# The second attention layer written out in beats, with fp32r score stacks of 50 rows

## The chip, the cores and the metric

One core of a Trainium2 chip runs the whole program. The metric is the device time of one launch in microseconds (us). The kernel before ran three times; the profile shows one further execution.

## The reference

Two layers, each attention over a context and then a mixture of experts, with a norm ahead of each and the result added to x. The part that the change touches is the second layer's attention and the head of its router:

```python
q = layernorm(x) @ Wq + bq              # 4 batches, 512 rows, width 256
k, v = ctx @ Wk + bk, ctx @ Wv + bv     # 16 heads of 16
attn = softmax(q @ k.T * 16 ** -0.5)    # per batch and head, 512 x 512
x = x + (attn @ v) @ Wout + bout
xt = layernorm(x)                       # rows for the router and the experts
logits = xt @ gate_w.T                  # 15 experts, 3 per row
```

The scores go into an exponential, so their products are built from split numbers: a high part, and one or two remainders.

## The kernel before

The program runs in blocks, one behind the other, and no engine enters a block before all have left the last: `layer0` (L923), `experts0` (L1678), then for the second layer `project` (L235), `attend` (L448), `route1` (L1924), `experts1` (L2172) and `combine` (L1897). Inside a block every engine has its own list of instructions, written out by hand, and waits on semaphores.

`project` makes the values of all four batches first (PE L398 and L400, copied by ACT L362), then all key units, then all query units. A unit is 128 columns of the product by 512 rows of a batch (`Split.product`, L189). Each is split in three bf16 parts (L203, L211, L216, L220) and stored to DRAM (L228). Meanwhile DVE adds the gathered results of the first layer's experts into x (L1893), POOL gathers them (L1882).

`attend` takes 16 groups of four heads. For each it loads two stacks of 96 rows (L444), six products of split parts laid one below the other, `QS` and `KS`. The row maxima of the scores come first: 16 matmuls of 512 columns (L534), each reduced by DVE (L682). The maxima are turned (L542), negated, split, and go by DMA (L495) as two more rows into `QS`, so that the scores (L553, now 98 rows, transposed) come out with the maximum taken off. ACT takes the exponential of two banks at once (L659). The value product (L565) runs with four heads side by side, 32 columns each, in plain fp32, and has a row of ones that gives the sums. The inverse sums are brought back over the columns by L577, L695, L647, L586 and multiplied in at L700. Maxima run two groups ahead of scores, values one group behind.

`route1` begins with the output projection (L793), adds it to x (L2102), norm, transposes and logits (L2009, L1998). Meanwhile SP loads the small matrices, W1 (L1967), and when the projection has read the attention result, W2 into its place (L1970). Then come the routing chain on DVE, the first shared product (L2024), the scaling of W2 on ACT (L2088), the transposed weights of the rows (L2054, L2091), and the rest of the shared expert (L2036 to L2040). POOL scatters the rows (L1985).

The first layer, `layer0`, is already written as one block in beats, and matters here as an example. In a beat PE does two maxima matmuls of one head pair (L1074), then 15 beats behind two scores (L1096), then half a key tile of values (L1109); DVE reduces both maxima in one instruction (L1557), ACT takes two exponentials (L1431). PSUM tiles for maxima and for all side work come from a ring of two (`Ring`, L887). Side work (projections, transposes, norm) stands at written beats. Its heads have 4 columns, so its stacks have 26 rows, in strips of 32.

Of the kernel before, what the change touches and what calls it, by code (L numbers as in the profile page):

```python
# [100 lines left out]
class Norm:  # L101

    def __init__(self, sb, sem, name):
        self.stats, self.mv, self.dev = sb(f"st{name}", [P, NT, 6]), sb(f"mv{name}", [P, NT, 2]), sb(f"dev{name}", [P, NT])
        self.var_ready, self.dev_done, self.done = sem(f"var_ready{name}"), sem(f"dev_done{name}"), sem(f"done{name}")

def norm_stats(dve, link, ln, src, b):  # L110
    for t in range(b * TPB, (b + 1) * TPB):
        ins = dve.bn_stats(ln.stats[:, t, :], src[:, t, :])
    link(ins)
    for t in range(b * TPB, (b + 1) * TPB):
        ins = dve.bn_aggr(ln.mv[:, t, :], ln.stats[:, t, :])
    ins.then_inc(ln.var_ready, 1)

def norm_root(act, env, ln, b):
    act.wait_ge(ln.var_ready, b + 1)  # L120
    ts = slice(b * TPB, (b + 1) * TPB)
    act.activation(ln.dev[:, ts], ln.mv[:, ts, 1], ACT.Sqrt, bias=env.eps[:, :]).then_inc(ln.dev_done, 1)

def norm_apply(dve, link, ln, src, dst, b):
    dve.wait_ge(ln.dev_done, b + 1)
    ts = slice(b * TPB, (b + 1) * TPB)
    link(dve.reciprocal(ln.dev[:, ts], ln.dev[:, ts]))
    for t in range(b * TPB, (b + 1) * TPB):
        dve.tensor_scalar(dst[:, t, :], src[:, t, :], ln.mv[:, t, 0:1], ln.dev[:, t:t + 1],  # L130
                          ALU.subtract, ALU.mult).then_inc(ln.done, 1)

def setup(nc, env):

    with ExitStack() as ctx:
        sb, ps, sem = scope(nc, ctx)
        const0 = sem("su_const0")
        block = ctx.enter_context(nc.Block())

        @block.gpsimd
        def _(pool):
            pool.memset(env.zeros[:, :], 0.0)
            for m in (env.ident, env.sums):
                pool.memset(m[:, :], 0.0)
            pool.memset(env.ones[:, :], 1.0)
            pool.memset(env.eps[:, :], EPS)
            pool.memset(env.before[:, :], 1.0)
            pool.memset(env.earlier[:, :, :], 1.0).then_inc(const0, 1)
            pool.wait_ge(const0, 1)  # L150

            pool.affine_select(out=env.ident[:, :], in_=env.ident[:, :], compare_op=ALU.not_equal, fill=1.0,
                               base=0, pattern=[[-1, P]], channel_multiplier=1)

            pool.affine_select(out=env.sums[:, :], in_=env.sums[:, :], compare_op=ALU.not_equal, fill=1.0,
                               base=-HP, pattern=[[-VW, GH]], channel_multiplier=1)

            pool.affine_select(out=env.before[:, :], in_=env.before[:, :], compare_op=ALU.is_gt, fill=0.0,
                               base=0, pattern=[[1, P]], channel_multiplier=-1)

            pool.affine_select(out=env.earlier[:, :, :], in_=env.earlier[:, :, :], compare_op=ALU.is_gt,
                               fill=0.0, base=0, pattern=[[1, E1], [-1, E1]], channel_multiplier=0)
            pool.iota(env.iota[:, :], [[1, TILES1]], base=0, channel_multiplier=0,
                      allow_small_or_imprecise_dtypes=True)

def fill_slots(pool, env, n):

# [10 lines left out]
class Split:  # L179
# [9 lines left out]
    def product(self, pe, i, src):  # L189
        w, half, b = self.units[i]  # L190
        if i >= 2:
            pe.wait_ge(self.r1_done, i - 1)
# [2278 lines left out]
```

## Time and profile before

| | us |
|---|---|
| three runs | 1477.6, 1491.9, 1495.0 |
| median | 1491.94 |
| the profiled execution, its own time | 1496.19 |
| its span, first to last instruction | 1494.5 |

| engine | busy us | share |
|---|---|---|
| PE | 1242.5 | 83% |
| weight loads | 786.7 | 53% |
| DVE | 750.6 | 50% |
| ACT | 540.1 | 36% |
| POOL | 391.1 | 26% |

### The profile page before, as it was taken

The page shows a single profiled execution, that of the slowest core. Times are in us where ns is not written, and L with a number is a line of the kernel's source. Part 1 is how long each engine was busy: PE and PEld are TensorE (multiplying, and loading weights), DVE is VectorE, ACT ScalarE, POOL GpSimd, SP SyncE. Part 2 cuts the span into 40 slices and gives each one's busy share as a digit, 9 for nine tenths or more (in the row PEclk, how much of TensorE's full clock was granted, in tenths as well). Part 3 has the DMA queues.
Part 4 walks back from the last instruction along what each step waited for, and adds up shares of the span by engine and source line. Part 5 has one row for each costly group of instructions (what it writes and reads, how often), then busy time and mean ns, then how long its engine had stood idle before and what let it go on. Part 6 is the DMA issues. An engine that isn't in the chain of part 4 may idle for free. (4 is left out here: it accounts for less than half of the span.)

```text
span 1494.5 us, 20591 instructions
## 1 busy us (share of the span) xinstructions
PE 1242.5 (83%) x6458; PEld 786.7 (53%) x6459; DVE 750.6 (50%) x1532; ACT 540.1 (36%) x1067; POOL 391.1 (26%) x435
## 2 busy tenths in 40 slices
PE   4799993599999999979568999988859989999900
PEld 2333442599999999945222333336825545555500
DVE  5576622356655556430858888852361124444423
ACT  1285450344543344301334666662140113332200
POOL 3153355223332223040600000000017301111156
PEclk7596655699999999965777999998779999999955
DMA  3460100231333222040441211204702312222134
GB/s 96 169 261 28 45 27 35 104 104 61 121 121 104 88 72 77 18 152 0 141 148 43 65 53 56 64 9 116 245 18 104 154 36 81 82 83 84 64 100 132
DMA packets 95101, 132.93 MB, mean 89 GB/s; under 512 B 19723, under 2 KB 74353, under 8 KB 94903
## 3 DMA queue, kind: packets, MB, share of 16 engines
q1 hardware_dynamic: 80694, 90.09, 19.0%
q0 software_dynamic: 14336, 41.94, 8.2%
q8 instruction: 40, 0.66, 0.2%
q14 instruction: 31, 0.25, 0.1%
HBM read 86.72 MB, written 45.61 MB: 89 GB/s over the span
## 5 line engine op out<-in xcount | busy, mean ns | idle before, releaser
L682 DVE TENSOR_REDUCE M<-S 128x1 f32<-128x512 f32 x256 | 166.3, 686 | 38.0 <-PE S L534 36.1
L659 ACT ACTIVATE PT<-S 128x1024 f32<-128x1024 f32 x128 | 130.9, 1025 | 71.7 <-PE S L553 71.6
L2245 PE MATMUL H<-W,XST 128*128 x248 | 122.2, 616 | 2.1 <-issue 0.9
L1845 DVE TENSOR_TENSOR HTm0l<-HFm,HTm0h 128x320 fp32r<-128x320 f32 x128 | 121.8, 951 | 1.0
L534 PE MATMUL S<-KS,QS 96*128 96x512 bf16 x256 | 105.7, 416 | 19.9 <-PEq L240 10.6
L870 POOL TENSOR_TENSOR w12l<-stage,w12h 128x1024 fp32r<-128x1024 f32 x28 | 67.9, 2426 | 202.3 <-ACT w12h L864 202.2
L1851 DVE TENSOR_TENSOR HFm<-Um,SGm 128x320 f32<-128x320 f32 x128 | 62.3, 487 | 81.0 <-ACT SGm L1814 80.6
L1814 ACT ACTIVATE SGm<-Gm 128x320 f32<-128x320 f32 x128 | 55.9, 437 | 119.1 <-PE Um L1772 118.2
L1785 PE MATMUL Ym<-w3h,HTm0h 128*128 128x256 f32 x320 | 93.4, 292 | 0.0
L1557 DVE TENSOR_REDUCE M<-S 128x2 f32<-128x1024 f32 x64 | 77.0, 1222 | 30.0 <-PE S L1074 29.5
L1785 PE MATMUL Ym<-w3h,HTm0l 128*128 128x256 f32 x320 | 90.5, 283 | 0.0
L1785 PE MATMUL Ym<-w3l,HTm0h 128*128 128x256 f32 x320 | 90.5, 283 | 0.0
L2223 POOL DMA_DIRECT2D ys<-YS x62 | 33.5, 541 | 213.9 <-DVE YS L2339 213.9
L1772 PE MATMUL Gm<-XSTm0h,w12h 128*128 128x320 f32 x256 | 82.3, 321 | 8.0 <-DVE HFm L1851 6.9
L534 PEld LDWEIGHTS S<-KS,QS 96*128 96x128 bf16 x256 | 25.8, 101 | 111.8 <-DVE M L682 89.4
L2326 DVE TENSOR_TENSOR HB<-H,B 128x512 f32<-128x512 f32 x62 | 42.9, 692 | 81.4 <-PE H L2245 81.4
L1431 ACT ACTIVATE PT<-S 128x512 f32<-128x512 f32 x128 | 69.4, 594 | 38.4 <-PE S L1096 38.1
L553 PE MATMUL S<-QS,KS 98*128 98x512 bf16 x256 | 78.0, 389 | 4.5 <-DMA QS<-NM 3.0
L1772 PE MATMUL Gm<-XSTm0l,w12h 128*128 128x320 f32 x256 | 79.8, 312 | 0.0
L1772 PE MATMUL Gm<-XSTm0h,w12l 128*128 128x320 f32 x256 | 79.7, 311 | 0.0
L1772 PE MATMUL Um<-XSTm0h,w12h 128*128 128x320 f32 x256 | 79.7, 311 | 0.0
L1772 PE MATMUL Um<-XSTm0h,w12l 128*128 128x320 f32 x256 | 79.6, 311 | 0.0
(278 smaller groups left out, 2650.9 us busy)
## 6 DMA issues: line engine op xcount, KB each, us to landing
stage<-in_W12T SPq DMA_DIRECT2D x32, 512.0 KB, 6.1
xs<-zeros POOLq DMA_DIRECT2D x25, 512.0 KB, 5.3
stage<-in_W3T SPq DMA_DIRECT2D x16, 512.0 KB, 3.9
XS<-xs SPq DMA_DIRECT2D x62, 128.0 KB, 2.0
ys<-YS POOLq DMA_DIRECT2D x62, 128.0 KB, 2.0
W<-in_fc1T SPq DMA_DIRECT2D x2, 3840.0 KB, 21.4
QS<-scrq SPq DMA_DIRECT2D x96, 64.0 KB, 2.2
KS<-scrk SPq DMA_DIRECT2D x96, 64.0 KB, 2.2
```

The costliest lines, as they stand in the source:

```text
L534: pe.matmul(S1[:, q % 2, :], QS[0:ROWS, slot, h, q * P:(q + 1) * P], KS[0:ROWS, slot, h, :], start=True, stop=True).then_inc(s1_ready, 1)
L553: m = pe.matmul(S2[:, u, j, :], KS[0:ROWS + SHIFT, slot, h, kt * P:(kt + 1) * P], QS[0:ROWS + SHIFT, slot, h, :], start=True, stop=True)
L659: act.activation(PT[:, c % 2, h, 2 * u:2 * u + 2, :], S2[:, u, :, :], ACT.Exp, scale=lay.scale).then_inc(exp_done, 1)
L682: dve.tensor_reduce(M[:, c % 2, h * TPB + q:h * TPB + q + 1], S1[:, q % 2, :], AX.X, ALU.max).then_inc(max_done, 1)
L870: pool.tensor_tensor(ew.part(1, s, c), ew.stage[:, c % STAGES, :], ew.part(0, s, c).bitcast(F32), ALU.subtract).then_inc(ew.low_done, 1)
L1431: act.activation(PT[:, at % SLICES, h + j, :], S2[:, j, :], ACT.Exp, scale=(D / H0) ** -0.5).then_inc(exp_done, 1)
L1557: dve.tensor_reduce(M[:, n % 3, at:at + TPB + 1:TPB], out[:, :, :], AX.X, ALU.max).then_inc(S1.done(("max", c)), 1)
L1772: m = pe.matmul(bank[:, c % 2, 0:HALF], ew.w12[a][s][:, k, f:f + P], XST[b][:, k, half * HALF:(half + 1) * HALF], start=(k == 0 and (a, b) ...
L1785: m = pe.matmul(Y[:, (s * NTE + i) % 2, 0:D], HT[a][:, j, i * P:(i + 1) * P], ew.w3[b][s][:, j, :], start=(j == 0 and (a, b) == PASSES[0]) ...
L1845: dve.tensor_tensor(HT[1][:, j, at], HF[:, c % HFS, :], HT[0][:, j, at].bitcast(F32), ALU.subtract).then_inc(h_done, 1)
L1851: dve.tensor_tensor(HF[:, c % HFS, :], U[:, c % 2, 0:HALF], SG[:, c % 2, :], ALU.mult).then_inc(hf_done, 1)
L2245: m = pe.matmul(H[:, c % 2, :], XST[:, c % 2, k, :], W1[:, k, bass.ds(e, 1), :], start=(k == 0), stop=(k == KD - 1))
```

## The change

`project`, `attend` and the head of `route1` are replaced for the second layer by one block, `layer1`, built like `layer0`. The first layer is not touched (the removed classes and functions served the second layer alone).

- 128 beats (16 groups of 8), each with two maxima matmuls, two scores 14 beats behind, and, in every second beat, the four value matmuls of a whole key tile. Beats from -10 on hold the first batch's projections.
- Queries and keys are split in two parts of type fp32r (in place of three of bf16), three products in place of six: 48 rows for maxima, 50 for scores. Two heads lie at rows 0 and 64.
- The projections of batch b, its norm, output projection, second norm, transposes and logits are side work at written beats. The sums are read from the turned value product (a transpose of 4 x 128 columns), so the spreading of the inverse goes away. The root is a power on POOL in place of ACT's square root. Value and output biases are added on DVE and POOL.
- The exponential covers 512 columns an instruction, the maximum 1,024.
- `route1` starts at the routing chain. W2 has its own memory and is loaded right behind W1.

```diff
+E_HEADS = 16
+LEAD1 = 14
+TERMS1 = {"q": (0, 0, 1), "k": (0, 1, 0)}
+NC1 = BEATS1 * NG1
+SH1 = HP * 3
...
+def layer1(nc, env, ins, ex):
...
+        parts = sb("parts1", [P, PARTS1, 2, SEQ], F32R)
+        QS, KS = (sb(f"{n}1", [P, SLOTS1, 2, SEQ], F32R) for n in ("QS", "KS"))
...
+        S1 = Ring(sem, "s1l", [ps(f"S1{i}1", [P, 2, SEQ]) for i in range(2)])
+        S2, PV, MISC = ps("S21", [P, 2, SEQ]), ps("PV1", [P, SEQ]), ps("MISC1", [P, SEQ])
...
+        unit_t = [-9, -8, -3, -2]
+        for b in range(1, BATCH):
+            for w, h, t in (("k", 0, 32 * b - 27), ("k", 1, 32 * b - 25), ("q", 0, 32 * b - 17), ("q", 1, 32 * b - 15)):
...
+        def ends(b):
+            return 32 * b + 37 + LA
...
+            found += [("v", b) for b in range(BATCH) if t == (-7 if b == 0 else 32 * b - 4)]
+            found += [("xnt", b) for b in range(BATCH) if t == (-4 if b == 0 else 32 * b - 18)]
+                found += [(n, b) for n, d in (("ont", 1), ("out", 3), ("xft", 6), ("router", 8)) if t == e + d]
...
+            def maxima(c):
...
+                    at = slice(64 * j, 64 * j + SH1)
+                    m = pe.matmul(out[:, j, :], QS[at, n % SLOTS1, hp, q * P:(q + 1) * P], KS[at, n % SLOTS1, hp, :],
...
+            def scores(s):
...
+                    at = slice(64 * j, 64 * j + SH1 + SHIFT)
+                    wait(pe, exp_done, 2 * s + j - 1)
...
+            def values(n, kt):
...
+                for h in range(GH):
+                    m = pe.matmul(PV[VW * h:VW * (h + 1), :], VA[:, b % 2, kt, GH * g + h, :],
+                                  PT[:, (4 * n + kt) % SLICES, h, :], start=(kt == 0), stop=(kt == TPB - 1))
...
+            for t in range(T0, T_END):
+                s = t - LA
+                if 0 <= t < NC1:
+                    maxima(t)
+                if t % BEATS1 == 1 and 1 <= t // BEATS1 <= NG1:
+                    turn_max(t // BEATS1 - 1)
+                if 0 <= s < NC1:
+                    scores(s)
+                if s >= 3 and (s - 3) % 2 == 0 and (s - 3) // 2 < TPB * NG1:
+                    values(*divmod((s - 3) // 2, TPB))
+                if s >= 13 and (s - 13) % BEATS1 == 0 and (s - 13) // BEATS1 < NG1:
+                    turn_out((s - 13) // BEATS1)
+                for name, b in tasks(t):
+                    side[name](b)
...
+            dve.memset(VA[:, :, :, :, :], 1.0).then_inc(va_ones, 1)
+            dve.memset(KS[32:64, :, :, :].bitcast(F32), 1.0)
+            dve.memset(KS[96:128, :, :, :].bitcast(F32), 1.0)
+            dve.memset(QS[32:64, :, :, :].bitcast(F32), 0.0)
+            dve.memset(QS[96:128, :, :, :].bitcast(F32), 0.0).then_inc(kones, 1)
...
-            sp.wait_ge(wo_ready, NT)
...
-            out_projection(pe, env, lay, pw, wo_ready, x_done)
...
-            pick(dve, link, env, w, E1, K1, lgp[:, :, :], False)
+            pick(dve, link, env, w, E1, K1, env.lg[:, :, :], False)
```

## Rows read from the trace of the kernel before

**Rows 1.** Stages: start:end and length, busy us per engine, granted clock, DMA.

```profile
core 0: us, PE busy (x) PEld busy (x) DVE busy (x) ACT busy (x) POOL busy (x), PEclk, DMA share, GB/s
648.60:704.00 55.40, 50.39 (x96) 26.76 (x96) 10.56 (x9) 8.40 (x60) 17.61 (x18) 0.50 0.29 91
704.00:775.20 71.20, 41.99 (x97) 19.10 (x97) 44.73 (x108) 26.33 (x49) 23.73 (x18) 0.76 0.42 130
...
801.30:1028.40 227.10, 211.01 (x1198) 74.57 (x1198) 161.03 (x270) 147.37 (x175) 8.60 (x14) 0.97 0.17 47
1028.40:1082.50 54.10, 49.98 (x224) 45.00 (x224) 19.24 (x68) 8.22 (x14) 3.66 (x4) 0.78 0.78 249
1082.50:1120.70 38.20, 21.59 (x56) 10.02 (x55) 23.43 (x102) 18.59 (x40) 5.81 (x6) 0.78 0.05 17
```

**Rows 2.** Groups of 801.3 to 1028.4: busy us, mean ns, idle before and releaser.

```profile
L682 DVE TENSOR_REDUCE M<-S 128x1 f32<-128x512 f32 x223 | 144.9, 686 | 31.5 <-PE S L534 31.0
L659 ACT ACTIVATE PT<-S 128x1024 f32<-128x1024 f32 x128 | 130.9, 1025 | 71.7 <-PE S L553 71.6
...
L565 PE MATMUL PV<-PT,VG 128*32 128x512 f32 x512 | 68.4, 610 | 4.8 <-ACT OSB L640 4.8
```

**Rows 3.** Timeline of the first layer's beats: start us, length us, engine, line.

```profile
95.10 0.39 PE L1074 MATMUL S<-KS,QS 32*128 32x512 bf16 x2
95.11 0.39 PE L1096 MATMUL S<-QS,KS 32*128 32x512 bf16 x2
95.43 0.64 PE L1109 MATMUL PV<-PT,VA 128*32 128x256 f32 x8
95.64 4.81 DVE L1557 TENSOR_REDUCE M<-S 128x2 f32<-128x1024 f32 x4
98.18 2.16 ACT L1431 ACTIVATE PT<-S 128x512 f32<-128x512 f32 x4 [0.39 <-PE S L1096]
98.73 0.39 PE L1074 MATMUL S<-KS,QS 32*128 32x512 bf16 x2
```

**Rows 4.** Timeline of the second layer's attention, a whole tile of values.

```profile
863.70 1.07 PE L565 MATMUL PV<-PT,VG 128*32 128x512 f32 x8
864.69 0.09 PEld L534 LDWEIGHTS S<-KS,QS 96*128 96x128 bf16 x1 [0.84 <-DVE M L682]
```

**Rows 5.** Line L1785 alone, an fp32r weight load: duration ns min/median/max.

```profile
L1785 PEld LDWEIGHTS Ym<-w3h,HTm0h x320: 187/192/193, 312.0 to 643.0; 128*128 128x128 f32 x160
```

**Rows 6.** Timeline rows of PE: transposes, router, fp32 products of 512 columns.

```profile
124.27 1.97 PE L1148 MATMUL S<-ident,XF 128*128 128x128 f32 x8
...
1065.89 3.44 PE L1998 MATMUL lgp<-gate,XFT 128*128 128x15 f32 x16
...
1132.66 14.00 PE L2024 MATMUL pg<-XFT,s 128*128 128x512 f32 x32
```

**Rows 7.** Stretches of the first layer, L1074 alone; x counts its matmuls.

```profile
71.40:180.00 108.60, 23.29 (x98) 4.81 (x98) 0.75 0.30 115
82.00:118.00 36.00, 7.54 (x40) 1.79 (x38) 1.00 0.55 219
```

**Rows 8.** Stretches of the first layer, all engines, as in rows 1.

```profile
126.00:132.50 6.50, 6.10 (x60) 3.31 (x58) 3.65 (x9) 3.56 (x6) 2.83 (x5) 0.98 0.01 3
...
157.00:180.50 23.50, 22.40 (x132) 10.19 (x130) 14.67 (x35) 10.63 (x21) 9.55 (x13) 0.50 0.00 1
```

**Rows 9.** Timeline rows of DVE: a norm behind its root, and a memset.

```profile
8.33 1.38 DVE L1513 TENSOR_SCALAR XN<-X,mv,rs 128x256 f32<-128x256 f32 x4 [1.46 <-POOL rs L1268]
...
650.35 6.88 DVE L327 MEMSET VA<- 128x8192 f32 x1 [6.30 <-issue]
```

**Rows 10.** A stretch of the load of W1: us, clock, DMA share, GB/s.

```profile
1042.00:1048.00 6.00, 1.00 1.05 387
```

**Rows 11.** Timeline row of POOL, released by the last small load.

```profile
1040.29 3.66 POOL L1981 TENSOR_SCALAR s<-s,smul 128x256 f32<-128x256 f32 x4 [36.35 <-DMA s<-in_s_fc2T]
```

**Rows 12.** Groups of 1082.5 to 1215.9, columns as in rows 2.

```profile
L1985 POOL DMA_INDIRECT xs<-B,slot x48 | 46.4, 966 | 83.7 <-DVEq L2149 69.4 <-issue 14.3
...
L2088 ACT ACTIVATE ON<-ON,mult 128x256 f32<-128x256 f32 x30 | 12.1, 494 | 0.0
```

More of the change, by code:

```diff
@@ L98, in carve @@
     return sb
[L101 to L116, printed above, removed]
@@ L119, in norm_root @@
[L119 to L131, printed above, removed]
@@ L134, in setup @@
[L134 to L164, printed above, removed]
@@ L2063, in _ @@
         def _(act):
-            for b in range(BATCH):
-                norm_root(act, env, ln1, b)
-            for n in range(TPB * KD):
-                t4, k = divmod(n, KD)
-                act.wait_ge(tp_ready, n + 1)
-                act.copy(XFT[:, k, t4 * SEQ:(t4 + 1) * SEQ], pg[:, n % 2, :]).then_inc(xft_done, 1)
             act.wait_ge(lg_sub, 1)
@@ L2401, in program @@
         env.xs1, env.ys1 = dram("xs1", [TILES1 * P, D]), dram("ys1", [TILES1 * P, D])
-        for lay in (lay0, lay1):
-            lay.scr = {w: dram(f"scr{w}{lay.name}", [3, lay.groups, GH * HP, SEQ], BF16) for w in "qk"}
+        env.scr1 = {w: dram(f"scr{w}1", [2, BATCH * E_HEADS // GH, GH * HP, SEQ]) for w in "qk"}
         ex0 = Slots(K0, env.ys0, env.slot0, env.wt0, 0)
         ex1 = Slots(K1, env.ys1, env.slot1, env.wt1, NT * K0)
-        def attention(sb, sem, lay, experts=None):
-            env.ON = sb(f"ON{lay.name}", [P, lay.groups, SEQ])
-            env.wo_zero, env.wo_loaded = sem(f"wo_zero{lay.name}"), sem(f"wo_loaded{lay.name}")
-            with ExitStack() as values:
-                vsb, _, vsem = scope(nc, values)
-                env.stacks = Stacks(vsb, vsem, lay, BATCH * lay.halves * (1 if experts else 2))
-                env.VA = vsb(f"VA{lay.name}", [P, lay.groups, TPB, GH * VW])
-                if lay is lay0:
-                    env.zeros = vsb("zeros", [P, ZROWS * D // P])
-                    setup(nc, env)
-                project(nc, env, ins, lay, experts)
-                attend(nc, env, ins, lay)
         with ExitStack() as first:
@@ L2427, in program @@
             sb, _, sem = scope(nc, second)
-            attention(sb, sem, lay1, ex0)
+            env.XF, env.XFT, env.lg = sb("XF1", [P, NT, D]), sb("XFT1", [P, KD, TOK]), sb("logits1", [P, NT, E1])
+            layer1(nc, env, ins, ex0)
             env.W1 = sb("W1", [P, KD, E1, 2 * FF1])
```

975 lines of the change are left out of this document (428 added, 547 removed).

## The prediction

> **What bounds the kernel now.** I read the stage table first, then the groups of the attention stage, then single beats.
> The stage table [rows 1] cuts the second layer's attention into pieces that follow one another: value products 648.6 to 704.0, key and query products to 775.2, maxima of two groups alone to 801.3, the sixteen head groups to 1028.4, output projection, norm and router logits to 1082.5, then to 1120.7 the routing chain, after which TensorE runs the shared expert without a gap. 648.6 to 1120.7 is 472.1 us. The reader is to see that PE is 50.4 busy in 55.4 us in the first row at a granted clock of 0.50, the 1.2 GHz level, and 211.0 in 227.1 us in the row from 801.3 at 0.97. In that row DVE has 161.0 and ACT 147.4: PE leads.
> The groups [rows 2] say what a head group costs there: 16 reductions of 686 ns, 8 exponentials of 1025 ns, 16 score matmuls of one pass, 16 value matmuls, over 227.1/16 = 14.2 us a group.
>
> **The model for the new order.** The first layer of this same kernel is already written in beats: two maxima, two scores, half a key tile of values. Its timeline [rows 3] shows what a beat is: at 95.10 two maxima start together, the two scores with them at 95.11 because their row strips differ, half a tile of values at 95.43. The maxima three beats on start at 98.73, 1.21 us a beat. Four reductions in a row take 4.81 us (1.20 each), four exponentials 2.16 us (0.54 each). I use 1.25.
> The new layer has 128 such beats, with three differences: 48 to 50 rows a head in 64-row strips (maxima and scores of a beat no longer run four at a time), weights and data fp32r, and the values of a whole key tile in every second beat.
> A whole tile of values holds PE from 863.70 to the next maxima at 864.69, 0.99 us [rows 4]. The scores have two banks, so score j waits for exponential j of the beat before. Two beats, walked through on PE from the second score of a value beat: 0.32 (score and change to values, 95.11 to 95.43), values 0.99, maxima 0.23, next score. That is 1.54 us; 0.39 to its end and about 0.1 to ACT give 2.0; two exponentials 1.08; 0.07 back to PE. Sum about 3.15 us for two beats, 1.58 a beat. ACT works 2.16 of that and DVE 2.40, so neither is the bound; each waits on PE. The fp32r weights take 192 ns to load where bf16 takes 90 [rows 4, 5]; the scores' loads stand behind their wait, so up to 0.1 us more a score on the path: 1.58 to 1.68. I take 1.60. The upper neighbour is this; the lower one is 1.25, where the values hide as the halves do.
> The Trainium skill (TensorE: Matmul & The Clock Gate, Weight-path perf modes) says that fast weight load serves types other than FP32; it does not say on which side fp32r stands. Were fp32r served too, the sum would be 2 us less for the middle stretch, at 1.58.
>
> **Side work, on PE between beats.** Costs at 2.4 GHz from [rows 6]: 32 records of 512 fp32 columns in 14.0 us, so 0.43 a record and 0.22 for 256 columns; eight transposes 1.97 us at 1.2 GHz, 1.0 at 2.4; sixteen router records 3.44 at the low clock, 1.75 at the high. With about 0.15 us for each change of matrix shape: a key or query unit (4 records) 1.88, values of a batch (16 records of 256) 3.55, output projection the same, three runs of eight transposes 1.05 each, router 1.9, a turned output 0.68, a turned maximum 0.22. In beats 14 to 127 there are 10 units, 3 of each batch task, 13 turned outputs and 14 turned maxima: 18.8 + 10.65 + 10.65 + 9.45 + 5.7 + 8.8 + 3.1 = 67 us.
> Check of the method on the first layer [rows 7]: 20 beats lie between 82 and 118 (40 maxima). 20 x 1.25 = 25, side work there 10.9, sum 35.9; measured 36.0 at clock 1.00. Over 71.4 to 180.0: 49 beats, 61 us, side work 29, sum 90; measured 108.6 at clock 0.75. So the sum is exact where the clock is high, and 20% short where it comes and goes. For layer two the surcharge lies between 0 and 20%. I take 10%: its side work fills the array (512 and 256 columns over 128 rows), where layer one has 32 and 8 columns.
>
> **Sum, part by part.**
> First stage to the first maxima: 55 us. Five DVE memsets of 4,096 elements at half of 6.88 each [rows 9], begun 1.8 us in, end at 19; two remainders 1.5; values of batch 0 at the low clock 6.8 and their copy 1.2, at 28.5; eight gathered rows 4; statistics 1.8; root 1.46 [rows 9], apply 1.4, transposes 1.97, copy 1.0, at 40.5; two query units at the low clock 3.4 each and ACT and DVE behind 1.7, at 49; SP then issues six loads in 2.8 and they land 2.2 later. The old first stage took 126.6 us for the same (to 775.2); the gathers of batches 1 to 3 and three quarters of the products move into the beats.
> Beats 0 to 13, maxima alone: DVE 14 x 1.20 + 8 adds of 0.49 + statistics 1.8 + two remainders 1.5 = 24, and two key units at the low clock during which DVE starves about 3 us each: 30.
> Beats 14 to 127: 114 x 1.60 = 182, side work 67, surcharge 25, less 4 for side work that falls where PE would wait for an exponential: 270.
> Beats 128 to 141, no maxima: 14 x 1.58 = 22.
> Tail, one batch in series: last exponentials and values 2.9, copy, turn and normalize 2.4, transposes and copy 3.0, projection at the low clock 6.8, add 1.3, statistics 1.9, root 1.5, apply 1.5, transposes and copy 3.1, router 3.5: 28. The old head of the next stage (54.1 us) is this for four batches.
> New start of the routing stage to its first shared product: the old one starts at 1082.5 and reaches it in 38.2. Now its loads start only here. Its seven small loads end about 11.7 us in (issued from 1028.6, and POOL, released by the last, starts at 1040.29 [rows 11]), so the first shared products run 11.7 to 27, ranks and comb are done at 40.5. But ACT stands in its queue before the scaling of W2, and the comb copies stand behind it. W1 and W2 and the rest are 13.4 MB, at 387 GB/s [rows 10] 34.6 us from 6 us in: 42. Scaling 12.1 [rows 12], copies 3.3: 58. This wait is new, because before it hid under the projection; nothing else is behind it but TensorE. Bounds 45 (no wait for W2) and 60.
> Sum 55 + 30 + 270 + 22 + 28 + 58 = 463 in place of 472.1: 9 us less. The scatter (48 issues, 46.4 us and 14.3 between them [rows 12], 61 us) starts at 37 and stays under the 95 us of shared products; layer one, the experts and the last combination are untouched. Adding the bias and eight gathers a batch are POOL's, which is busy 8.6 of 227.1 us in the old stage [rows 1]; they lie beside the beats. What SP issues in a group (12 stack loads, 2 shifts) is 6.7 us of a 18 us group.
> 1494.5 - 9 = 1485.4 for the span of the profiled execution. That execution took 1496.2 and the median is 1491.9, so 2.6 below the span: 1483.
>
> **Rivals.**
> Slower, one mechanism: the clock. In the first layer it stood at 0.75 over 71.4 to 180, and at 0.50 through all of 157.0 to 180.5 [rows 7, 8], with PE reported busy 95% of it. PE then works at most 2.0 us a beat (four passes of 0.43, 1.71 of values, 0.28 of changes, halved) and the side work doubles: 114 x 2.0 + 134 = 362 for 270, and about 10 more at both ends. The whole stage low gives 1585; it is slower by 2% (above 1522) once some 40% of the stage lies low beyond what the surcharge has. For it: the new layer spends more of its time in transposes and 15-column products, and half rows of the array idle. Against it: the old stage held 0.97 with the same values [rows 1], and these sides are wide.
> By the Trainium skill (same page, Part 4) transposes do not count as busy for the clock gate, which would make this rival likelier, since 44 of them a batch now stand in the beats. The trace does not bear it out: eight transposes run from 124.27 to 126.2 and the clock is 0.98 right behind them, from 126.0 to 132.5 [rows 6, 8].
> Slower, second: the two fp32r matmuls of a beat do not run together. Rows show it for bf16 in 32-row strips only [rows 3]. Then 0.22 more for maxima and again for scores, 0.44 to 0.88 on the path of two beats: 28 to 56 us, 1511 to 1539.
> Faster: side work hides in PE's own waits. PE works 2.1 of 3.15 us, so 38 of 114 beats' worth of time is free. Then DVE is the bound: per batch 38.4 of reductions, 3.9 adds, 3.6 statistics, 2.8 applies, 3 remainders, 2.4 bank sums, 2.7 normalizing, 57 us, 1.79 a beat, 204 for 270. All of it gives 1417; half of it, and no surcharge from the clock, 1440 to 1455. For it: the exact sum between 82 and 118 left no room there, since PE was full; here it has gaps. Against it: PE takes its work in order and a side task at an odd beat stands right behind the values.
>
> **Numbers.** My forecast (1463 to 1510): 0.47. Faster rival (1440 to 1460): 0.22. Pairs apart: 0.11. Low clock: 0.20, spread from 1510 to 1585. Below 1462, faster by over 2% (about what a measurement of this kernel can tell from no change): 0.24. Above 1522: 0.07 + 0.17 and 0.03 of the forecast's own tail: 0.27. Between: 0.49. The range leaves out the faster rival's low end and the low clock above 1555: 1448 to 1555. The forecast's own is 1463 to 1510.
>
> **What would show it.** The beats: maxima starts 3.1 to 3.3 us apart over two beats at clock 1.00, with a gap of ACT of 0.9 us behind each value tile; starts 2.5 apart would be the faster rival. The two maxima of a beat starting within 0.05 us is the pair; 0.2 apart is the rival. The granted clock of the stage: about 0.85; under 0.7 is the low clock. First maxima 55 us into the layer, its end 405 us in, the first shared product 58 us after that with ACT released by the load of W2. The forecast fails if the base beat or the side work is off by 15%, 40 us.

## The result, and the profile after

Median **1518.48 us** (1514.44 to 1523.2) against 1494.24 us (1477.64 to 1496.79) for the kernel before, measured beside it; ratio **1.0177**, 95% interval 1.0146 to 1.0208. The change made the kernel slower by 24 us. The forecast was 1483, 9 us faster; its range, 1448 to 1555, holds the result, its direction is wrong. The profiled execution took 1521.07, span 1519.4, 24.9 over the span before. Ratios leave out executions in the chip's slower state, of which there were two: one of e1 (1839.94) and one of e11 (1464.42).

The stretches of the changed kernel, columns as in [rows 1]: to the first maxima, beats 0 to 13, beats 14 to 127, beats 128 to 141, the tail of the last batch, the routing stage to its first shared output product, the shared expert.

```profile
648.30:700.30 52.00, 20.60 (x42) 11.06 (x42) 24.67 (x29) 3.76 (x5) 15.91 (x21) 0.60 0.42 130
700.30:727.00 26.70, 17.34 (x41) 6.29 (x41) 20.32 (x26) 2.93 (x4) 0.61 (x2) 0.63 0.34 101
727.00:1016.20 289.20, 246.67 (x1214) 111.35 (x1212) 180.35 (x245) 144.74 (x270) 37.50 (x68) 0.88 0.22 64
1016.20:1052.10 35.90, 30.68 (x99) 9.25 (x95) 3.58 (x6) 17.18 (x33) 0.43 (x2) 0.50 0.00 1
1052.10:1077.30 25.20, 15.18 (x70) 10.13 (x69) 5.29 (x16) 3.70 (x5) 1.20 (x2) 0.77 0.00 0
1077.30:1136.70 59.40, 20.84 (x54) 9.97 (x54) 23.42 (x102) 18.59 (x40) 20.28 (x21) 0.64 0.79 262
1136.70:1237.90 101.20, 96.51 (x287) 55.89 (x288) 15.37 (x27) 8.24 (x12) 29.76 (x31) 0.93 0.21 81
```

| term | forecast | measured |
|---|---|---|
| to the first maxima | 55 | 52.0 |
| beats 0 to 13 | 30 | 26.7 |
| beats 14 to 127 | 270 | 289.2 |
| beats 128 to 141 | 22 | 35.9 |
| tail | 28 | 25.2 |
| routing stage to its first shared output product | 58 | 59.4 |
| everything behind it, against before | 0 | +8.9 |

The rows add to 488.4 where the forecast had 463; with 8.9 more behind (1519.4 - 1136.7 = 382.7, before 1494.5 - 1120.7 = 373.8) that is the 34 us between 1485.4 and 1519.4. Two rows of the table carry most of it, beats 14 to 127 and 128 to 141, and the second stands at a clock of 0.50 throughout. A repeat of the same kernel (e13, span 1520.8) divides it otherwise: 296.1 us in beats 14 to 127 and only 3.2 more than before behind the block.

The groups that answer to [rows 2], over the whole attention:

```profile
L1740 DVE TENSOR_REDUCE M<-S 128x2 f32<-128x1024 f32 x128 | 152.3, 1219 | 46.6 <-PE S L1389 44.4 <-DVE parts L1717 2.1
L1647 ACT ACTIVATE PT<-S 128x512 f32<-128x512 f32 x256 | 138.8, 593 | 119.6 <-PE S L1413 116.9
L1413 PE MATMUL S<-QS,KS 50*128 50x512 f32 x256 | 84.7, 507 | 16.1 <-ACT PT L1647 15.6
```

ScalarE works 139 us and waits 117 for scores; VectorE waits 44 for maxima. Two beats at the full clock, PE and ACT, answering to [rows 3] and [rows 4]:

```profile
949.36 1.06 PE L1424 MATMUL PV<-PT,VA 128*32 128x512 f32 x8 [0.16 <-issue]
950.35 0.50 PE L1389 MATMUL S<-KS,QS 48*128 48x512 f32 x2
950.69 0.40 PE L1413 MATMUL S<-QS,KS 50*128 50x512 f32 x2
950.93 0.40 PE L1389 MATMUL S<-KS,QS 48*128 48x512 f32 x2
951.19 2.27 ACT L1647 ACTIVATE PT<-S 128x512 f32<-128x512 f32 x4 [0.96 <-PE S L1413]
951.84 0.98 PE L1413 MATMUL S<-QS,KS 50*128 50x512 f32 x2 [0.51 <-ACT PT L1647]
952.75 1.06 PE L1424 MATMUL PV<-PT,VA 128*32 128x512 f32 x8
```

The chain has the links of the forecast: values 0.99, maxima 0.34, score to first exponential 0.50, that exponential and the way back 0.65, second score 0.49, to the values 0.42, sum 3.39 where the forecast took 3.20 (its own links add to 3.18, not 3.15). Two fp32r products take 0.50 together (two bf16 ones 0.39 in [rows 3]), so the pair overlaps, its starts 0.11 apart.

### The profile page after: what moved, and what is told of

Read it like the earlier page. It is cut to its first block and busy times, and to the rows that moved or that the text cites. A ratio compares the mean times of both kernels' runs of the same rounds, so it can differ in the third digit from the quotient of the medians.

```text
span 1519.4 us, 19659 instructions
## 1 busy us (share of the span) xinstructions
PE 1198.4 (79%) x6266; PEld 767.8 (51%) x6267; DVE 730.9 (48%) x1364; ACT 520.8 (34%) x1084; POOL 399.6 (26%) x482
## 5 line engine op out<-in xcount | busy, mean ns | idle before, releaser
L1647 ACT ACTIVATE PT<-S 128x512 f32<-128x512 f32 x256 | 138.8, 593 | 119.6 <-PE S L1413 116.9
L1740 DVE TENSOR_REDUCE M<-S 128x2 f32<-128x1024 f32 x128 | 152.3, 1219 | 46.6 <-PE S L1389 44.4
L1413 PE MATMUL S<-QS,KS 50*128 50x512 f32 x256 | 84.7, 507 | 16.1 <-ACT PT L1647 15.6
L1389 PE MATMUL S<-KS,QS 48*128 48x512 f32 x256 | 68.9, 537 | 32.8 <-DVE parts L1717 11.8
L909 DVE TENSOR_REDUCE M<-S 128x2 f32<-128x1024 f32 x64 | 77.1, 1222 | 30.7 <-PE S L426 30.2
L1424 PE MATMUL PV<-PT,VA 128*32 128x512 f32 x512 | 82.5, 723 | 4.0 <-issue 2.2
L783 ACT ACTIVATE PT<-S 128x512 f32<-128x512 f32 x128 | 69.3, 594 | 33.0 <-PE S L448 32.6
```

The source lines that it names most:

```text
L783: act.activation(PT[:, at % SLICES, h + j, :], S2[:, j, :], ACT.Exp, scale=(D / H0) ** -0.5).then_inc(exp_done, 1)
L909: dve.tensor_reduce(M[:, n % 3, at:at + TPB + 1:TPB], out[:, :, :], AX.X, ALU.max).then_inc(S1.done(("max", c)), 1)
L1389: m = pe.matmul(out[:, j, :], QS[at, n % SLOTS1, hp, q * P:(q + 1) * P], KS[at, n % SLOTS1, hp, :], start=True, stop=True)
L1413: pe.matmul(S2[:, j, :], KS[at, n % SLOTS1, hp, kt * P:(kt + 1) * P], QS[at, n % SLOTS1, hp, :], start=True, stop=True).then_inc(s2_ready, 1)
L1424: m = pe.matmul(PV[VW * h:VW * (h + 1), :], VA[:, b % 2, kt, GH * g + h, :], PT[:, (4 * n + kt) % SLICES, h, :], start=(kt == 0), stop=(kt ...
L1647: act.activation(PT[:, at % SLICES, 2 * hp + j, :], S2[:, j, :], ACT.Exp, scale=HP ** -0.5).then_inc(exp_done, 1)
```

## The experiments

"Low time" in the expectations is time at TensorE's lower level in the clock record. Ratios are to the kernel before on the same chip; the changed kernel has 1.0177 (1.0146 to 1.0208), and 1.0150 (1.0096 to 1.0204) in its repeat e13. The expectation of e5 places the new beats near an edge of the clock; that was a guess, and no run measures such an edge.

**e1: W2's load first.**

```diff
-            for k in range(KD):
-                sp.dma_start(env.W1[:, k, :, :], ins["fc1T"].rearrange("e (k p) f -> k p e f", p=P)[k]).then_inc(env.w1_loaded, 16)
             for k in range(FF1 // P):
                 sp.dma_start(env.W2[:, k, :, :], ins["fc2T"].rearrange("e (k p) d -> k p e d", p=P)[k]).then_inc(env.w2_loaded, 16)
+            for k in range(KD):
+                sp.dma_start(env.W1[:, k, :, :], ins["fc1T"].rearrange("e (k p) f -> k p e f", p=P)[k]).then_inc(env.w1_loaded, 16)
```

> The only edit: the two loads of W2 are issued ahead of the two of W1. Theory (W2's load is what the 58 us to the first shared product end on): W2 then lands near the end of the first shared products instead of 44.5 us into the stage, the 12.1 us scaling on ScalarE ends before or with the comb transposes, and the shared products of the first tiles begin 43 to 45 us after the layer instead of 59.6: 15 us less, about 1503. Rival (the routing chain on VectorE ends last anyway, the load only hides it): no more than 3 us less.

1496.22, 1504.79, 1512.72 and one execution at 1839.94; 1508.76 is the median of all four, ratio 1.0125 (1.0078 to 1.0172). ScalarE's timeline, of the changed kernel and then of this one:

```profile
1121.57 12.07 ACT L1959 ACTIVATE W<-W,mult 128x256 f32<-128x256 f32 x30 [15.55 <-DMA W<-in_fc2T]
1133.54 1.04 ACT L1962 COPY combT<-pw 15x512 f32<-15x512 f32 x2
```

```profile
1098.52 0.69 ACT L1951 ACTIVATE GE<-pg,s1b 128x512 f32<-128x512 f32 x1 [2.75 <-PE pg L1901]
1099.10 12.06 ACT L1959 ACTIVATE W<-W,mult 128x256 f32<-128x256 f32 x30
1112.94 0.57 ACT L1962 COPY combT<-pw 15x512 f32<-15x512 f32 x1 [1.78 <-PE pw L1931]
```

The wait for W2 (15.55) is gone and the copies wait for PE's transposes of comb, the matrix of the rows' weights for the experts. First shared output product 45.4 us after the layer instead of 59.4. The term of the forecast was right, and 14 us of it are only the order of two loads. The total gains less: 4 to 8 us by the ratios, whose intervals overlap, so the total does not show the 15 us expected.

**e2: half a tile of values in every beat.**

```diff
-            def values(n, kt):
+            def values(n, kt, part):
...
+                at = slice(part * SEQ // 2, (part + 1) * SEQ // 2)
...
-                if s >= 3 and (s - 3) % 2 == 0 and (s - 3) // 2 < TPB * NG1:
-                    values(*divmod((s - 3) // 2, TPB))
+                if s >= 3 and (s - 3) // 2 < TPB * NG1:
+                    values(*divmod((s - 3) // 2, TPB), (s - 3) % 2)
```

> The only edit: values of half a key tile (256 columns) in every beat, as the first layer has them, instead of a whole tile in every second beat. Theory (two beats are one chain scores, values, maxima, scores on TensorE with ScalarE waiting behind the whole tile, 3.46 us measured at full clock): the two halves now fit beside the two exponentials, two beats cost 2.5 to 2.9 us, and 57 such pairs of beats give 30 to 50 us less: 1470 to 1490. Rival (TensorE's own work bounds, or the clock falls lower because it waits less evenly): no more than 10 us less, 1508 to 1525.

1488.83, ratio 0.9991 (0.9967 to 1.0014): 28 us from one change by the first ratio, 24 by the repeat's. One head group at the full clock, then beats 14 to 127 and 128 to 141:

```profile
929.00:941.90 12.90, 12.46 (x106) 5.37 (x108) 10.44 (x12) 9.22 (x18) 0.42 (x2) 1.00 0.21 61
725.10:997.80 272.70, 245.97 (x1656) 117.92 (x1652) 182.50 (x246) 146.65 (x272) 37.26 (x68) 0.89 0.22 68
997.80:1019.50 21.70, 21.12 (x156) 8.35 (x152) 2.59 (x5) 16.33 (x32) 0.42 (x2) 0.95 0.01 2
```

A group falls from 14.40 (shown under e14) to 12.90. Of that 0.81 are turns (transposes), so two plain beats take about 3.0 us for 3.39, not 2.5 to 2.9: PE is now busy 97% of the group. The middle gives 16.5 us, and the last beats 14.2, most of that the clock (0.50 to 0.95). The clock of the middle is still 0.89, so PE's fuller beats alone did not hold it up.

**e3: scores ahead of the maxima in a beat.**

```diff
-                if 0 <= t < NC1:
-                    maxima(t)
-                if t % BEATS1 == 1 and 1 <= t // BEATS1 <= NG1:
-                    turn_max(t // BEATS1 - 1)
                 if 0 <= s < NC1:
                     scores(s)
+                if 0 <= t < NC1:
+                    maxima(t)
+                if t % BEATS1 == 1 and 1 <= t // BEATS1 <= NG1:
+                    turn_max(t // BEATS1 - 1)
```

> The only edit: in each beat TensorE issues the scores before the maxima. Theory (ScalarE waits for scores that stand behind the maxima, 0.23 us in every second beat, and behind the maxima's wait for a PSUM tile held by VectorE's remainder of a key or query unit, about 0.9 us in each of 10 units): 57 x 0.23 = 13 and 10 x 0.9 = 9 us less, 1496 to 1506. Rival (VectorE needs the maxima that early and the wait only moves to it): within 5 us of the changed kernel.

1558.47, ratio 1.045 (1.0407 to 1.0493): a miss, in the other direction. Part of it is an oversight of the edit:

```profile
777.46 0.73 PE L1389 MATMUL S<-KS,QS 48*128 48x512 f32 x2
778.13 0.28 PE L1402 MATMUL MISC<-ident,MS 128*32 128x128 f32 x1
778.45 0.27 ACT L1637 ACTIVATE NM<-MISC 32x128 fp32r<-32x128 f32 x1 [1.04 <-PE MISC L1402]
```

The turned maximum now comes behind the maxima's own wait, ScalarE waits for it 1.04 us, and the exponentials stand behind that in its queue. Most of the rest goes with the clock:

```profile
771.30:786.60 15.30, 12.41 (x71) 4.29 (x69) 11.73 (x13) 9.79 (x20) 6.13 (x8) 1.00 0.38 105
727.20:1059.60 332.40, 286.01 (x1219) 124.48 (x1216) 186.32 (x248) 145.13 (x273) 37.30 (x68) 0.76 0.18 56
```

A plain group costs 0.9 us more, 13 in the stretch; the stretch costs 43 more, and its clock is 0.76 in place of 0.88. PE waits more at the full clock (busy 81% of this group, 88% of the changed kernel's), and the low clock that went with it cost more than the waiting; that the one caused the other is not shown. (Two plain beats take 3.39 us either way, so the maxima ahead of the scores cost nothing there: the scores wait for an exponential as long.)

**e4: idle products in the last beats.**

```diff
+                if NC1 <= t < NC1 + LA:
+                    filler(t)
```

(`filler` issues the maxima pair of the last stack twice into a tile of the ring.)

> The only edit: in the fourteen beats after the last maxima TensorE repeats four 512-column products of 48 rows into a free PSUM tile, of no use to the result. Theory (the clock stands at its low level from 1008.5 to 1066.5 because TensorE waits too much there): with less idle time the clock rises inside the stretch, two beats fall from 4.61 to about 3.5 us, and the stretch from 36 to 27 to 32 us: 1509 to 1515. Rival (the clock there does not follow what TensorE does): it stays low and the fillers cost 14 x 0.4 to 0.8 us: 1524 to 1530.

1511.41, ratio 1.015 (1.0122 to 1.0179), no better than the changed kernel's repeat. Beats 128 to 141 of the profiled execution, which at 1495.53 was the fastest of five:

```profile
1005.50:1033.70 28.20, 25.80 (x154) 10.99 (x150) 3.66 (x6) 17.17 (x33) 0.43 (x2) 1.00 0.00 1
```

28.2 us at 1.00 where the changed kernel takes 35.9 at 0.50 looks like the theory, but the trace doesn't show that the idle products raised the clock: it was at 1.00 over the 4 us before the first of them, where the changed kernel was already at 0.50, and an execution without them (e14, below) keeps 1.00 there and takes 25.0. In the profile of e1, also with 50 rows and without them, the clock came in at 1.00, fell, and the stretch took 32.7 us at 0.63. So they may have held the clock; whether they pay is open.

**e5: every maxima pair twice.**

```diff
-                for j in range(2):
+                for j in (0, 1, 0, 1):
```

> The changed kernel with the two maxima products of each beat issued twice into the same tile; the second pair is of no use. Theory (the clock falls where TensorE stands idle, and the beats lie near that edge): the low time between the first score and the last (103 us in the changed kernel's profile) falls below 50 us and gives back most of what the extra pairs cost (128 x 0.23 = 29 us at the full clock): 1510 to 1530. Rival (the low time has nothing to do with TensorE's idle time): low time as before, 1545 to 1560.

1524.79, ratio 1.0249 (1.0185 to 1.0314). Beats 14 to 127:

```profile
730.40:1022.40 292.00, 260.19 (x1440) 124.94 (x1438) 181.28 (x244) 145.03 (x271) 37.31 (x68) 0.93 0.20 63
```

114 x 0.23 = 26 us of products added, and the stretch is 2.8 us longer than the changed kernel's profile. About half of the 26 went into PE's waits: two plain beats take 3.62 us (values start at 947.28 and 950.90) for 3.39. The rest is made up by the clock, 0.93 for 0.88, but that is one execution, and the same beats without doubling have 0.85 to 0.92 in four others with 50 rows (under e14). The low time did not fall below 50 us: some 40 in the middle by its mean clock, and all of the last beats, 35.9 us at 0.50. The total lies in the theory's range, the low time doesn't. By the ratios the doubling costs 11 to 15 us: less than the products' own time, but not nothing.

**e6: early loads** (with e2's half tiles). Context, weights and turned inputs are carved from W2's buffer, and from beat 96 on SP issues W2 in ten pieces and then the small inputs.

```diff
+                if t >= 96 and t % 2 == 0 and (t - 96) // 2 < 10:
+                    k, e = divmod((t - 96) // 2, 5)
...
...
```

> Half tiles of values in every beat, and W2 (in ten pieces) and the small inputs of the routing stage loaded inside the merged block from beat 96 on, into memory that context, turned inputs, weights and parts have left. Theory (the 59.6 us from the block's end to the first shared output product are 12.1 us of small loads, then W2's load to 44.5 us, then its scaling): without those waits the scaling of W2 ends at about 28 us, comb at 29 to 30, and the stage takes 31 to 36 us: 24 to 28 us less than half tiles alone (1489): 1461 to 1467. Rival (the loads delay the stacks' and maxima's own transfers inside the beats and give it back): 1475 to 1495.

1462.99, ratio 0.9852 (0.9766 to 0.9938). Beats 14 to 127, then the routing stage:

```profile
728.90:1002.20 273.30, 245.33 (x1656) 117.48 (x1652) 182.09 (x246) 145.91 (x271) 37.31 (x68) 0.90 0.29 88
...
1046.90:1083.70 36.80, 20.40 (x54) 9.59 (x54) 23.34 (x102) 18.69 (x40) 9.84 (x10) 0.78 0.63 233
```

The stage takes 36.8 (e2: 59.9), under the old 38.2 [rows 1], and by these two profiles the transfers cost the beats 0.6 us. The time is in the range that the theory gave, and the gain stands clear of the noise (e2: 0.9991).

**e7: turned inputs later** (with half tiles): inputs turned at 16 beats ahead of their batch for 18, query units at 15 and 13 for 17 and 15, turning of the outputs' norm and router one beat later.

```diff
-            ... ("q", 0, 32 * b - 17), ("q", 1, 32 * b - 15) ...
+            ... ("q", 0, 32 * b - 15), ("q", 1, 32 * b - 13) ...
-            found += [("xnt", b) for b in range(BATCH) if t == (-4 if b == 0 else 32 * b - 18)]
+            found += [("xnt", b) for b in range(BATCH) if t == (-4 if b == 0 else 32 * b - 16)]
```

> Half tiles of values in every beat, and TensorE's turning of a batch's normalized rows two beats later (from 18 to 16 beats ahead of the batch), its query units two beats later, the turning of the outputs' norm and the router one beat later. Theory (at each of these places TensorE stands 3 us for the chain statistics on VectorE, root on GpSimd, apply on VectorE, and the clock falls right there): 3 x 3 us of stalls and most of the low time in the middle stretch (54 us) go, 10 to 25 us less than half tiles alone: 1465 to 1480. Rival (the stalls only move): 1483 to 1495.

1485.24, ratio 0.9978 (0.9948 to 1.0008), which overlaps e2's. PE's wait for the turned inputs in e2, then the same place in e7:

```profile
799.12 1.97 PE L1376 MATMUL S<-ident,XN 128*128 128x128 f32 x8 [3.07 <-DVE XN L1712]
```

```profile
797.70 1.07 PE L1376 MATMUL S<-ident,XN 128*128 128x128 f32 x8 [0.67 <-DVE M L1744]
```

The 3.07 us stall is gone, and these transposes run at the full clock; the stretch is 266.2 for 272.7 with a clock still at 0.89. The stalls were real, but the clock fell at other places instead, and the total is where the rival put it.

**e8: turns as ordinary products with the identity** (with half tiles).

```diff
-                        m = pe.transpose(out[:, k, j * P:(j + 1) * P], XN[:, j, k * P:(k + 1) * P], env.ident[:, :])
+                        m = pe.matmul(out[:, k, j * P:(j + 1) * P], XN[:, j, k * P:(k + 1) * P], env.ident[:, :], start=True, stop=True)
```

> Half tiles of values in every beat, and all transposes of the merged block (XN, XF, outputs, maxima) done as ordinary products with the identity. Theory of the Trainium skill (TensorE: Matmul & The Clock Gate, Part 4: transposes do not count as busy): the low stretches behind the turned tiles vanish or shorten, low time between first and last score under 30 us (66 with half tiles alone), 5 to 20 us less: 1469 to 1484. Rival (the clock falls on idle time and transposes count like anything else): low time and total unchanged within 5 us, but for the longer products: 1486 to 1497.

1497.61, ratio 1.0075 (1.0034 to 1.0116). A turned output and a turned norm in e2, then in e8, and e8's beats 14 to 127:

```profile
814.83 0.65 PE L1437 MATMUL MISC<-ident,OSB 128*128 128x128 f32 x4
816.70 1.09 PE L1446 MATMUL S<-ident,ON 128*128 128x128 f32 x8
```

```profile
823.07 1.16 PE L1437 MATMUL MISC<-ident,OSB 128*128 128x128 f32 x8
825.39 2.05 PE L1446 MATMUL S<-ident,ON 128*128 128x128 f32 x16
```

```profile
729.80:1013.00 283.20, 256.77 (x1794) 134.57 (x1790) 182.44 (x246) 145.84 (x271) 37.33 (x68) 0.93 0.21 66
```

As a product a turn is two records for one and takes about twice as long. The clock of the stretch is 0.93 for 0.89, and that is the direction of the rule of the Trainium skill (TensorE: Matmul & The Clock Gate, Part 4) that transposes do not count as busy; but the clock of one and the same stretch differs by more than that between executions (under e14), so this run neither bears the rule out nor refutes it. As a change of the kernel it costs 9 us by the medians, 13 by the ratios.

**e9, e13, e14, e15: 64 rows in the scores.** QS holds zeros and KS ones in rows 50 to 63 of each strip, so the result is the same.

```diff
-                    at = slice(64 * j, 64 * j + SH1 + SHIFT)
+                    at = slice(64 * j, 64 * j + 64)
```

> The changed kernel with the scores over 64 rows of each strip in place of 50; the fourteen further rows hold ones against zeros, so they add nothing. Theory (TensorE's time goes by columns and records, not by the rows that it contracts): a pair of scores takes 0.50 us as before and the time is within 5 us of the changed kernel, 1512 to 1524. Rival (fewer rows are less work, or more rows hold the clock): more than 8 us either way.

1506.25, ratio 1.0086 (1.0041 to 1.0132), single times 1493.85 to 1514.91 where the changed kernel had none under 1514 in ten. That spoke for the rival, but on another chip; so both again on one chip.

> The changed kernel once more, on the same chip as the next three. If the chip or the day made the difference to the 64-row run, this shows 1500 to 1510 with single times near 1495; if not, 1514 to 1523 as before.

> The changed kernel with scores over 64 rows, once more. Theory A (rows matter through the clock: more rows of the array at work keep it from falling in some executions): again 5 of 10 or more single times under 1503, median 8 to 15 us under the changed kernel of the same chip, less low time in the beats. Theory B (rows don't matter, the first 64-row run met a chip on which the clock fell less): within 4 us of the changed kernel of the same chip.

> Half tiles of values in every beat and scores over 64 rows. Theory A: 5 to 12 us under half tiles alone (ratio to the kernel before 0.991 to 0.996, where half tiles alone had 0.9991). Theory B: ratio 0.997 to 1.001.

The changed kernel 1515.85, ratio 1.015 (1.0096 to 1.0204); with 64 rows **1495.40, ratio 1.0028 (1.0 to 1.0056)**, none of 12 times over 1502.04 where the six with 50 rows are 1500.18 and 1511.88 to 1522.47; half tiles with 64 rows 1481.89, ratio 0.9932 (0.9904 to 0.9961) where e2, on another chip, had 0.9991. A plain group of the changed kernel:

```profile
942.30:956.70 14.40, 12.68 (x71) 4.72 (x69) 11.05 (x12) 9.54 (x19) 0.43 (x2) 1.00 0.22 57
```

and of e14, with its beats 14 to 127 and 128 to 141:

```profile
933.40:947.80 14.40, 12.70 (x72) 4.71 (x70) 11.06 (x12) 9.57 (x19) 0.42 (x2) 1.00 0.20 57
726.90:1001.70 274.80, 231.46 (x1214) 103.49 (x1212) 179.87 (x246) 144.73 (x270) 37.48 (x68) 0.94 0.22 67
1001.70:1026.70 25.00, 19.32 (x98) 6.13 (x94) 3.71 (x6) 17.19 (x33) 0.42 (x2) 1.00 0.01 1
```

The group is the same, 14.40 us, and its busy times differ by 0.03 us at most: no record is faster or slower for its rows. What differs between these two executions is the clock, 0.94 for 0.88 and 1.00 for 0.50: 14.4 and 10.9 us. But the clock differs between executions of one kernel too. Beats 14 to 127 of four others whose beats have the same instructions, with 50 rows e13 (the repeat of the changed kernel), e1 and e4, with 64 rows e9; then beats 128 to 141 of e13:

```profile
727.20:1023.30 296.10, 253.86 (x1216) 116.11 (x1212) 180.47 (x246) 144.86 (x270) 37.53 (x68) 0.85 0.20 62
726.80:1014.70 287.90, 245.39 (x1214) 109.25 (x1212) 179.92 (x246) 144.96 (x270) 37.46 (x68) 0.89 0.20 64
726.10:1005.50 279.40, 236.58 (x1216) 104.71 (x1212) 179.87 (x245) 144.78 (x270) 37.53 (x68) 0.92 0.21 66
728.10:1010.20 282.10, 238.87 (x1214) 105.93 (x1212) 180.29 (x245) 144.66 (x270) 37.49 (x68) 0.91 0.21 65
...
1023.30:1059.10 35.80, 30.59 (x99) 9.22 (x95) 3.52 (x6) 17.17 (x33) 0.43 (x2) 0.50 0.00 1
```

With 50 rows the middle took 279.4 to 296.1 us, with 64 rows 274.8 and 282.1: they overlap, so a profile of each does not price the rows; the times do. All six lie within 1 us of one line, 2.4 us for each 0.01 of the mean clock; extended to a clock of 1.00 it gives 261 us, an estimate of what these beats cost without low time. So the rows show nowhere but in the clock. The profiled execution of e9 also had 35.9 us at 0.50 in the last beats, and took 1514.91: the rows raise how often the clock holds, not how high. Times of at most 1502.04 came in 17 of 22 executions with 64 rows and in 1 of 16 with 50; on e9's chip, where 50 rows were not run, in 5 of 10.

**e10, e11, e12, e16: together.** e10 joins e6 and e7; e11 adds e4's fillers and moves the four memsets of QS and KS from VectorE to GpSimd behind its first gathers; e12 adds twelve idle products while PE waits for comb; e16 adds the 64 rows.

```diff
-            dve.memset(KS[32:64, :, :, :].bitcast(F32), 1.0)
+            link(pool.memset(KS[32:64, :, :, :].bitcast(F32), 1.0))
...
+            for i in range(12):
+                pe.matmul(spin[:, :], s1[:, 0, 0:P], XFT[:, 0, 0:SEQ], start=True, stop=True)
```

> Half tiles of values, early loads of W2 and the small inputs, and the later turns, together. Theory (the three act at different places): 1489 less 26 for the early loads less 4 for the later turns, 1456 to 1462. Rival (the loads in beats 96 to 126 and the later units meet): 1463 or more.

> The former, plus four idle products per beat in beats 128 to 141, plus the four memsets of QS and KS on GpSimd behind its first eight gathers in place of VectorE. Theory for the prologue (VectorE's five memsets, 22 us with their gaps, stand ahead of the gathered rows' sums and so of the first maxima): the first maxima come 8 to 14 us earlier than 52 us after the layer's start. Theory for the fillers: nothing or 1 to 2 us, since with half tiles that stretch is at the full clock already. Sum 1444 to 1452. Rival (the prologue ends on the loads of weights and stacks, not on VectorE): 1456 to 1462.

> The former, plus twelve 512-column products of no use behind the rank products of the routing stage, while TensorE waits for comb. Theory (the low clock in the first 15 to 25 us of the shared expert comes from that wait): the shared expert falls from 101 to 96 or 97 us and the comb transposes are not delayed: 3 to 5 us less than the former. Rival: no change, or 1 to 3 us more where the products run into the transposes.

> The fastest kernel so far (half tiles, early loads, later turns, fillers, memsets on GpSimd, products in the wait for comb) with scores over 64 rows. Theory A: ratio 0.960 to 0.969 and fewer single times above 1450; theory B: 0.970 to 0.975.

Medians 1456.35, 1447.50, 1446.83 and **1435.20** (e11 1441.02 without its execution at 1464.42); ratios 0.9789, 0.9700, 0.9727 (0.9648 to 0.9807) and **0.9642 (0.9588 to 0.9696)**. The last two are from different chips and their intervals overlap a little, so the gain of the rows is less sure here than in e14. e10 and e11 lie in the ranges of their theories, e16 in that of theory A. In e11 the first maxima come 40.6 us after the start (52.0 before the move), as expected; its fillers lengthened the last beats to 24.7 us, since with half tiles those were already at 1.00 (21.3 in e6). The idle products of e12 can't be told from e11: its shared expert takes 98.9 us for 97.2 in e11, not less. Start to first maxima, beats 14 to 127 and routing stage of e16:

```profile
648.30:688.10 39.80, 15.78 (x40) 8.54 (x39) 10.92 (x25) 3.76 (x5) 28.88 (x23) 0.67 0.52 162
714.00:969.60 255.60, 233.96 (x1654) 112.16 (x1650) 182.18 (x245) 146.02 (x272) 37.30 (x68) 0.95 0.31 95
1017.90:1054.30 36.40, 31.46 (x79) 14.29 (x79) 23.34 (x102) 18.59 (x40) 9.61 (x10) 0.88 0.64 235
```

## Why the prediction was wrong

**The steps that failed** are two, about equal in size; together they are more than the 34 us that the span missed by, since other terms were too high. One is the price of the work in the beats: two beats at 3.20 us and a key or query unit at 1.88, measured 3.39 and 2.80, together 20 us in beats 14 to 127, and 3 more in beats 128 to 141. The other is the clock outside the middle, put at nothing: 11 us in beats 128 to 141 and up to 8.9 behind the block. Without the one, or without the other, the changed kernel would still be 2 to 5 us behind the kernel before; it took both to lose 25.

**The rows of the scores** had no term either. The sum priced columns and records, which is right for a record's length, and said nothing of what 50 rows in place of 64 do otherwise. The same block with 64 rows is at 1.0028: 1515.85 - 1495.40, 20 us on one chip, are the rows, by way of the clock. That is no third part beside the two but the clock's loss seen from its other side, in the middle as much as in the last beats. "Half rows of the array idle" stood among the points for the clock rival, but as an argument and not as a term, and nothing in the trace before could size it. Why fewer rows lower the clock, the runs don't show; and with 64 rows the kernel is level with the one before, still not the 9 us faster.

**Beats 14 to 127, 270 forecast, 289.2 measured.** The structure was undersized and the clock hardly: 14.25 plain groups at 14.37 us (3.39 + 3.61 + 3.39 + 3.98) are 204.8 where 182 and 11.9 for turns were forecast, 10.9 more. The turns were right (0.81 a group for 0.90); two beats are 3.39 and not 3.20, mainly since the second fp32r product of a pair starts 0.11 us after the first and bf16's 0.01: maxima 0.34 for 0.23, score to values 0.42 for 0.32. A key or query unit costs 2.80 (6.19 us between two tiles of values, less 3.39) and not 1.88. A key unit on the timeline:

```profile
874.23 1.98 PE L1356 MATMUL S<-ctxT,wk 128*128 128x512 f32 x4
...
876.25 0.69 ACT L1624 ACTIVATE parts<-S,bk 128x512 fp32r<-128x512 f32 x1 [1.85 <-PE S L1356]
...
877.04 0.75 DVE L1717 SCALAR_TENSOR_TENSOR parts<-S,bk,parts 128x512 fp32r<-128x512 f32 x1 [1.26 <-ACT parts L1624]
...
877.85 0.49 PE L1389 MATMUL S<-KS,QS 48*128 48x512 f32 x2 [0.97 <-DVE parts L1717]
```

PE stands 0.97 us for VectorE's remainder (the low part of a split number), since the unit holds one of the ring's two tiles until then: 10 x 0.92 = 9 more. Less these 28.0 and the 36.5 of the other side work as forecast, 19.9 is left, where 25 less 4 was priced. That rest is not the clock alone: the other side work was not measured apart, and PE's waits for the turned inputs had no term (us in total, times, longest us):

```profile
PE S L1376 <- DVE XN L1708: 9.4, 3, 4.0
```

The line under e14 divides the stretch another way: 261 us without low time for the 245 forecast (182 + 67 - 4), and 28 for the clock for 25. By either way the structure is 16 to 20 us short and the clock's surcharge within a few us of what came. That the surcharge fits is luck: it was lowered to 10% because the side work fills the array, and e14 shows that the rows of the scores bear on the clock too. The forecast's own condition, a base or side error of 40 us, was not met; half of it was.

**Beats 128 to 141, 22 forecast, 35.9 measured.** The whole stretch was priced at the full clock. At that clock it takes 25.0 (e14): 3 us are structure, 11 the clock.

**Behind the block, 0 forecast, 8.9 measured.** The shared expert takes 101.2 at 0.93 where the kernel before took 95.2 at 1.00, which is 6.0 of it; the other 2.9 are not traced. "Untouched" held for its work and not for its clock. In e14 that part takes 100.6 at 0.92, so it is no matter of the rows. But in the repeat of the changed kernel it is all but gone:

```profile
1143.80:1240.00 96.20, 91.49 (x287) 52.97 (x288) 15.38 (x27) 8.24 (x12) 29.86 (x32) 0.98 0.22 85
```

The stage ahead of it is as long there, 59.4, and what lies behind the block only 3.2 over before. So the longer wait ahead does not explain the dip; some 6 of the 8.9 belong to the execution that was profiled; in e13 the low clock lies in beats 14 to 127 instead.

**Right.** To the first maxima 55 for 52.0, tail 28 for 25.2, and the routing stage 58 for 59.4 with ScalarE released by W2's load, as the term said; e1 and e6 show it by taking the wait away. With beats 0 to 13 (30 for 26.7) these terms are 7.7 us too high together, and hide that much of a miss of 42 us in the others. The fp32r weight loads of this block take 183 ns (median), near [rows 5], twice the bf16 row of [rows 4]: the Trainium skill's rule on fast weight load (TensorE: Matmul & The Clock Gate, Weight-path perf modes) left the side of fp32r open, and here it is the slow one.

**The rivals.** The low clock, given 0.20 and times from 1510 up, is in part what happened: the block's mean clock is 0.79 (0.85 was foreseen, under 0.7 was the rival's sign, and the same stages before had 0.83), with 0.88 and 0.50 in the two stretches that lost. Its price was low too: at 0.50 a beat takes 2.56 us (35.9 / 14) even without maxima, where at most 2.0 was allowed. I put it down to transposes and narrow products; the run that changed the transposes (e8) doesn't single them out. The pairs apart, given 0.11, came half true: starts 0.11 us apart lie between the 0.05 of the one sign and the 0.2 of the other, and 0.21 us of two beats (0.34 for 0.23, 0.42 for 0.32) are about 12 us over 57 pairs of beats. The faster rival, side work in PE's waits, did not come about in this kernel; with half tiles PE has hardly a wait left in a plain group (97% busy) and gains by that.

## What to carry to other kernels

Where TensorE's clock comes and goes, a smaller contraction was not free in this kernel: try the pair, with rows filled up where they cost no column, on one chip, and compare many times and not one profile of each. Price a beat by its own chain and give the clock a term of its own in every stretch, also in those with little work in them. A block that is split off loses what its loads hid under: list its loads by when they can start now, and put the one that something waits for first.

## What was not expected of the hardware

- Idle rows: fourteen rows a strip of zeros against ones took 20 us off (1515.85 to 1495.40 on one chip), with every record's length unchanged; in the profiles the clock of beats 14 to 127 is 0.85, 0.88, 0.89 and 0.92 with 50 rows, 0.91 and 0.94 with 64.
- The last beats, with whole tiles of values and no idle products, stand at 0.50 from end to end in the profiles where the clock was low when they began (35.9 us, 35.8 in e13, 35.9 in e9) and at 1.00 in e14 (25.0); only in e1 did it fall on the way (32.7). More products of no use did not buy time in the totals (e4 at 1.0150, e5 at 1.0249).
- Between executions of one kernel the intervals of the plain groups agree (one of 14.37 us in the changed kernel's profile and in e13's); their totals differ by where the clock falls.
